# Issuing two weight chunks and the first input pair later, between single adapter loads

### What does this kernel compute?

```python
def cond(x, adapter_mapping, W, b, lora_As, lora_Bs):
    A, Bm = lora_As[adapter_mapping], lora_Bs[adapter_mapping]
    lora_h = jnp.einsum('bti,bir->btr', x, A)
    return jnp.einsum('bti,oi->bto', x, W) + b + jnp.einsum('btr,bro->bto', lora_h, Bm) * 2.0

def ffn(x, W_base, b_base, W_router, A, B):
    xf = x.reshape(T, d_in)
    base, logits = xf @ W_base.T + b_base, xf @ W_router.T
    rw, sel = jax.lax.top_k(logits, 2)
    w = jnp.einsum('tk,tke->te', jax.nn.softmax(rw, axis=-1), jax.nn.one_hot(sel, 8))
    h = jnp.einsum('td,erd->ter', xf, A)
    return base + jnp.einsum('ter,te,eor->to', h, w, B) * 2.0

out = x + ffn(cond(x, slots, ...), ...)
```

### Which lines change?

SP issues the same loads in another order. After the second chunk and the base bias it waits until the first piece of chunk 0 has landed, and then issues k = 2. When the slot numbers are there it issues one adapter load, then k = 3, two adapter loads, x's first pair, and the other five adapters. Nothing else is changed.

```diff
-            for k in range(1, KB):
-                sp.dma_start(wt[:, k, :], w[:, k, :]).then_inc(w_in[k], 16)
-                if k == 1:
-                    sp.wait_ge(bsum_zero, 1)
-                    sp.dma_start(bsum[0:1, :], bbase).then_inc(bbase_in, 16)
-            sp.dma_start(xt[:, 0], x[:, 0]).then_inc(x_in[0], 16)
-
-            sp.wait_ge(idx_in, 16)
-            for b in range(NB):
+            sp.dma_start(wt[:, 1, :], w[:, 1, :]).then_inc(w_in[1], 16)
+            sp.wait_ge(bsum_zero, 1)
+            sp.dma_start(bsum[0:1, :], bbase).then_inc(bbase_in, 16)
+
+            def adapter(b):
                 slot = sp.value_load(idx_sb[0:1, b:b + 1], min_val=0, max_val=SLOTS - 1)
                 sp.dma_start(ab[:, b].rearrange("p c k r -> p (c k r)"),
                              tbl[bass.ds(slot, 1)].rearrange("s p n -> (s p) n")).then_inc(ab_in, 16)
+
+            sp.wait_ge(w0_in[0], 16)
+            sp.dma_start(wt[:, 2, :], w[:, 2, :]).then_inc(w_in[2], 16)
+            sp.wait_ge(idx_in, 16)
+            adapter(0)
+            sp.dma_start(wt[:, 3, :], w[:, 3, :]).then_inc(w_in[3], 16)
+            adapter(1)
+            adapter(2)
+            sp.dma_start(xt[:, 0], x[:, 0]).then_inc(x_in[0], 16)
+            for b in range(3, NB):
+                adapter(b)
             sp.dma_start(xt[:, 1], x[:, 1]).then_inc(x_in[1], 16)
```

### What does the profiler show before the change?

The page is one execution under the profiler, slowest core; times in us unless marked ns, Lnnn a source line. Parts: engine busy times, 40 slices in busy tenths (PEclk is TensorE's granted clock), DMA queues, the critical chain, the costliest instruction groups (busy, mean ns, idle before and its releaser), DMA issues.

```text
span 65.8 us, 1181 instructions
## 1 busy us (share of the span) xinstructions
PE 61.9 (94%) x424; PEld 60.8 (92%) x424; DVE 35.9 (55%) x103; ACT 21.5 (33%) x46; POOL 17.0 (26%) x30
## 2 busy tenths in 40 slices
PE   5999979999999999999999999999999999999930
PEld 5979879999999999998999999999999999999920
DVE  0056289998599667015935495002668363857320
ACT  0660358905989399127104100010201040020000
POOL 6810000000699982695390000010100000000000
PEclk9999999999999999999999999999999999999999
DMA  0899998219999004245559999700044000013532
GB/s 0 247 376 259 393 411 262 71 54 175 217 356 369 25 0 101 60 104 129 123 136 339 275 283 401 267 15 0 0 159 159 10 0 0 0 66 123 215 146 87
DMA packets 5865, 10.55 MB, mean 160 GB/s; under 512 B 731, under 2 KB 2523, under 8 KB 5860
## 3 DMA queue, kind: packets, MB, share of 16 engines
q1 hardware_dynamic: 5570, 10.15, 48.0%
q10 hardware_dynamic: 290, 0.33, 1.5%
HBM read 7.37 MB, written 2.10 MB: 144 GB/s over the span
## 4 chain that ended last, share of the span: by engine, by line
PE 83%; DMA 9%; SPq 1%; ACT 1%; DVE 1%; issue 1%
PE ps L661 26%; PE ps L673 19%; PE ps L567 17%; DMA wt<-w_chunks 9%; PE ps L721 9%; PE ps L628 5%; PE ps L696 2%; PE ps L701 2%; PE ps L684 1%; PE ps L707 1%; SPq L223 1%; ACT wt_hi L330 1%; PE ps L639 1%; DVE xn L520 1%
## 5 line engine op out<-in xcount | busy, mean ns | idle before, releaser
L661 PE MATMUL ps<-am,x_hi 128*128 128x384 f32 x64 | 16.6, 340 | 0.0
L673 PE MATMUL ps<-bm,x_hi 128*128 128x280 f32 x64 | 13.0, 297 | 0.0
L661 PEld LDWEIGHTS ps<-am,x_hi 128*128 128x128 f32 x64 | 11.4, 188 | 0.0
L661 PE MATMUL ps<-am,x_lo 128*128 128x384 f32 x32 | 10.8, 338 | 0.0
L297 POOL TENSOR_TENSOR x_lo<-xt,x_hi 128x512 fp32r<-128x512 f32 x8 | 10.8, 1367 | 0.0
L673 PEld LDWEIGHTS ps<-bm,x_hi 128*128 128x128 f32 x64 | 10.2, 188 | 0.0
L673 PE MATMUL ps<-bm,x_lo 128*128 128x280 f32 x32 | 9.3, 291 | 0.0
L567 PE MATMUL ps<-wt_hi 128*128 128x280 f32 (+1 forms) x32 | 7.4, 327 | 0.5 <-ACT wt_hi L330 0.3
L520 DVE TENSOR_TENSOR xn<-ps,xn 128x280 f32<-128x280 f32 (+1 forms) x16 | 6.1, 418 | 2.4 <-PE ps L721 2.3
L567 PE MATMUL ps<-wt_lo,wt_hi 128*128 128x280 f32 (+1 forms) x32 | 7.0, 316 | 0.0
L567 PE MATMUL ps<-wt_hi,wt_lo 128*128 128x280 f32 (+1 forms) x32 | 6.5, 310 | 0.0
(11 more groups left out here) (70 smaller groups left out, 98.5 us busy)
## 6 DMA issues: line engine op xcount, KB each, us to landing
xt<-x_t SPq DMA_DIRECT2D x4, 512.0 KB, 6.5
xn<-x_n SPq DMA_DIRECT2D x4, 512.0 KB, 6.0
out_n<-xn SPq DMA_DIRECT2D x7, 256.0 KB, 2.0
wt<-w_chunks SPq DMA_DIRECT2D x3, 582.0 KB, 6.6
g_st<-g_hl SPq DMA_DIRECT2D x12, 81.0 KB, 2.1
ab<-adapters SPq DMA_DIRECT2D x8, 64.0 KB, 2.7
wt<-w_chunks SPq DMA_DIRECT2D x2, 128.0 KB, 2.9
btt<-b_t SPq DMA_DIRECT2D x1, 256.0 KB, 5.0
```

What stands on the lines that cost most here:

```text
L661: last = mm(a_bank(b)[:, 0:R + WA], v[:, p, i, tok], am[:, i, level, at:at + R + WA], start=(i == 0 and n == 0), stop=False, skip_group_ch ...
L673: mm(b_bank(b)[:, 0:QB], v[:, p, i, tok], bm[:, i, level, :], start=(i == 0 and n == 0), stop=False, skip_group_check=True)
```

### How long did it take before?

| | |
|---|---|
| time, median of 3 runs | 67.0 us (66.91 to 67.09) |
| profiled execution, its own time | 67.57 us |
| its span in the profile | 65.8 us |
| PE (TensorE) busy | 61.9 us, 94% of the span |
| DVE (VectorE) busy | 35.9 us, 55% |
| ACT (ScalarE) busy | 21.5 us, 33% |
| POOL (GpSimd) busy | 17.0 us, 26% |
| granted TensorE clock | full in all 40 slices |

### What did the forecast say?

TensorE was taken to set the end almost alone, with one sizeable gap, at chunk 2. Gaining 0.48 us there and adding a 0.19 us wait before the G product gave about -0.3 us: 66.7 us, range 66.4 to 67.4.

### Faster or slower?

Run time went up by 0.9%.

The changed kernel took 67.64 us (median of 4 executions, 67.28 to 67.75) against 66.95 us (4 executions, 66.91 to 67.09): ratio 1.009, interval 1.0049 to 1.013. It is slower, where 66.7 us and a gain were forecast. Over all comparisons 25 of 93 executions of the kernel before took less than 67.10 us, and 1 of 28 of the changed kernel.

A forecast was written before the change was run, and what follows sets the result against it.

The forecast's parts named there:

- The gain of 0.48 us at chunk 2 (k = 1): TensorE's gap before weight chunk 2: start 8.62 could be 8.14 if its load lands 0.5 us earlier; all 0.48 us counted.
- The later adapters: On SP, two bulk issues of 0.43 us each among the adapter loads; last adapter expected 0.4 us later.
- The half microsecond that the first adapter was to win: On SP, the slot numbers may let the first adapter load go out some 0.5 us earlier.
- The new wait before the G product: TensorE before the G product's first weight load: 0.4 + 0.48 - 0.69, a new wait of 0.19 us.
- a slack of 0.69 us: Between VectorE's end at 18.52, which releases the G product, and its first weight load at 19.21.
- The strongest way to the other side: Slot numbers no earlier, x's issue again 1.13 us: last adapter 1.2 us later, G product 0.5 us later, 67.5 us.

### Why was the prediction wrong?

The prediction took a gain of 0.48 us at weight chunk 2 (its load lands late, TensorE waits), a last adapter 0.4 us later, a new wait of 0.19 us before the G product, and from them 66.7 us against 67.0 us. Measured were 67.64 us against 66.95 us.

**Main cause of the measured outcome: SP's issues of the two bulk loads between the adapter loads.** They make the last adapter later (its issue begins at 14.36 instead of 13.66 us, and ScalarE takes the adapters at 16.20 instead of 15.50). VectorE's first evictions of the weight product follow by the same 0.70 us, and TensorE waits 0.44 to 0.51 us before the G product in all three traces of the changed kernel, and not at all in both of the kernel before. This was isolated: two loads of 0.5 KB, put into the kernel before at the places where the change issues bulk loads, with all other loads left in their places, gave 67.63 us against 67.39 us (ratio 1.005, 1.0013 to 1.0087) and a wait of 0.55 us, with the last adapter's issue at the same 14.36 us; the fastest execution went from 66.83 to 67.50 us, 0.67 us, as much as the first comparison found between the medians. The other way round, freeing the last five adapter loads from the register reads brought the changed kernel from 67.51 to 67.11 us, and left the kernel before as it was (67.44 against 67.39 us).

**The gain of 0.48 us at chunk 2 (k = 1): right for the trace, wrong as a gain on the median.** This is the first step that failed. The changed kernel did lose the gap (1.18 us from group to group instead of 1.67). But the gap was read from one profiled execution of 67.57 us, and the time to beat was 67.0 us. Behind the first matmul with x all ten traces that were compared need 44.02 to 44.06 us, so the executions of 66.91 to 67.09 us must have started that part at about 22.9 to 23.0 us instead of 23.53; what they are ahead, 0.5 to 0.7 us, is at least as large as the whole gap. No trace of the kernel before at that speed exists, so the size of their gap is an estimate: at 66.95 us the G product starts at about 18.6 us (48.3 to 48.4 us lie behind it in the traces), and TensorE was ready for it at 18.52 us at the earliest in any trace, which leaves about 0.15 us for a gap at most. The only trace near that speed, 66.88 us, is of the kernel before with nothing added but the wait by which the later bulk loads are held back: it has no gap, and TensorE was ready at 18.54 us. A second trace of the kernel before, at 67.37 us, had a gap of 0.26 us. That added wait alone did not move the median at all, 67.31 against 67.28 us (ratio 0.9999, 0.9962 to 1.0035).

**The later adapters: the mechanism was right, the size uncertain.** The last adapter was forecast 0.4 us later. In the first trace of the changed kernel it was 0.70 us; the two later ones have the adapters taken at 15.92 and 15.85 us, 0.3 to 0.4 us behind the 15.50 and 15.54 of the kernel before, as forecast. The two issues cost 0.43 us each as expected. The half microsecond that the first adapter was to win did not come: the slot numbers landed at 4.48 us, 2.81 us behind the start of their issue, and SP had been free of x's issue at 4.52 us in the kernel before (3.39 + 1.13), so that there was hardly anything to win. The first adapter went out at 5.47 instead of 5.56, 0.09 us earlier. 0.86 less 0.09 is 0.77; the other adapters went out 0.07 us closer together.

**The new wait before the G product: right in kind, too small.** 0.19 us were forecast, as 0.4 + 0.48 less a slack of 0.69 us, and 0.51 us were measured. The slack was counted from VectorE's end (18.52) to the weight load (19.21). But even a load that waits for VectorE starts 0.11 us behind its end (19.22 to 19.33), so only 0.58 us were free. TensorE was 0.40 us earlier and not 0.48 (18.81 instead of 19.21), as its first real matmul started 0.11 us later in this execution (4.17 instead of 4.06). The sum is then 0.70 + 0.40 - 0.58, 0.52 us. Over both traces nearly nothing is left: x starts at 23.59 instead of 23.53.

**The strongest way to the other side was named, but priced too low.** Late adapters were given 67.5 us. Its slack was read in the trace of 67.57 us, in which TensorE reached the G product at 19.21, and its time was counted from the median of 67.0 us, in which TensorE is there about 0.6 us earlier by the estimate above, so that the slack is gone. Against such an execution, the G product at 19.33 instead of about 18.6 us is 0.7 us later, which is the measured 0.69. The terms were also short by themselves: with slot numbers no earlier and 1.13 us for x's issue, the last adapter is 0.43 + 1.13 = 1.56 us later and not 1.2. The range ended at 67.4 us.

**The size is smaller in general than first measured.** The G product takes the later of two bounds: in the traces of the kernel before TensorE, which waited for chunk 2, in those of the changed one the adapters. Where the first four executions of before lay at 66.95 us, the change cost 0.69 us; where 35 and 17 executions spread from 66.8 to 68.0 us, it cost 0.12 and 0.25 us in the medians (ratios 1.0003 and 1.0048, the first of them not to be told from nothing). What the change does over all comparisons is to take away the shortest times: 25 of 93 of the kernel before took less than 67.10 us, and 1 of 28 of the changed one. Whether the first chip really favours early landings or the four were a draw stays open. So does what lengthens single executions to 67.5 us and more when only the wait is added; two traces of other kernels showed about 0.4 us lost within the first chunk (k = 0) instead.

### What carries over to other kernels?

Hold the time of the profiled execution against the timed ones before a gap in its trace is booked as a gain: here the trace was 0.6 us slower than the median, and the gap was of that size. When a change reorders issues on one queue, price every item behind the inserted ones, and follow the last of them to its first consumer: here two issues of 0.43 us each reached TensorE through ScalarE's and VectorE's evictions. Where two chains meet at one product, write down when each allows it to start (here 3.13 us behind the adapters, and TensorE's own arrival) and take the later. In the one trace of less than 67 us (66.88 us) they stood at 18.54 and 18.57 us, so that advancing one can gain nothing there and delaying the other costs its full size.

### What did the runs show of the hardware?

An issue costs SP's time nearly whatever it moves: 0.36 and 0.32 us for 0.5 KB, 0.35 us for an adapter of 64 KB (0.43 us where its slot is fixed), 0.36 and 0.43 us for a chunk of 582 KB. It can take longer: x's first pair (512 KB), issued right behind three chunks, took 1.13 us in the trace of the kernel before, and 0.43 us in that of the changed one. Between two adapter issues SP spent 0.77 us on the slot number (7.41 to 8.18). The group of that register load in the trace of the changed kernel (engine, op, count, duration ns min/median/max, first and last start):

```profile
L229 SPq TENSOR_LOAD <-idx_sb x8: 263/270/469, 4.5 to 13.6; - x8
```

The Trainium skill, "DMA: Bandwidth & Descriptors", section "Latency and other measured facts", puts the floor of a `tensor_load` at about 600 ns. The row above has 270 ns for the median one, and the measurement decides; the whole way from one adapter's issue to the next, with address arithmetic and bounds check, is the 0.77 us above.

The landing of one and the same load spreads widely: chunk 2, issued at 1.66 to 1.68 us and followed from 2.52 us on by three bulk loads, was taken at 7.73, 7.54, 7.80 and 7.19 us in four traces with the old order; with the others held back until the first piece had landed at 6.04, 6.04, 6.03 and 6.02, but also at 7.09 and 7.07 us. Each of these six lies before each of the four, by 0.1 to 1.8 us, but one and the same order still spreads by up to 1.1 us.
